# Newton's square-root steps of four layer norms moved from VectorE to GpSimd, their application left on VectorE

## The diff under test

Four norms are added to ROOTS: in each of layers 2 and 3 the second norm of sequence 1 and the third norm of sequence 0. For these, VectorE forms the seed at the end of LS instead of in LR, GpSimd runs the twelve Newton instructions at LR, and VectorE waits for them ahead of LZ.

```diff
-ROOTS = ((0, 2, 1), (0, 3, 0), (0, 3, 1), (1, 3, 0), (2, 1, 0))
+ROOTS = ((0, 2, 1), (0, 3, 0), (0, 3, 1), (1, 3, 0), (2, 1, 0), (2, 2, 1), (2, 3, 0), (3, 2, 1), (3, 3, 0))
```

## What the kernel has to compute

```python
def _layernorm(x, g, b):
    mu = jnp.mean(x, axis=-1, keepdims=True)
    var = jnp.var(x, axis=-1, keepdims=True)
    return (x - mu) * jax.lax.rsqrt(var + EPS) * g + b
...
x = _attn(ln1(x), ln1(x), a1_...) + x          # self-attention, 512 keys
x = _attn(ln2(x), context, a2_...) + x         # cross-attention, 77 keys
h = ln3(x) @ ff_w1 + ff_b1
u, gate = jnp.split(h, 2, axis=-1)
x = u * jax.nn.gelu(gate, approximate=False) @ ff_w2 + ff_b2 + x
```

## Where the time went without the edit

| what | value |
|---|---|
| time, median of 3 runs | 1022.77 us (1022.25 to 1029.54) |
| profiled execution, its time | 1025.94 us |
| profiled execution, its span | 1024.1 us |
| PE busy | 905.7 us (88%) |
| DVE busy | 658.0 us (64%) |
| ACT busy | 463.2 us (45%) |
| POOL busy | 384.9 us (38%) |
| chain that ended last | PE 66%, DVE 22%, ACT 5%, issue 5%, POOL 2% |

### Profiler output for the unedited kernel

One profiled execution on the slowest core, in us unless ns is written; L12 is line 12 of the kernel. 1 busy time (PEld: TensorE's weight loads), 2 busy tenths in 40 slices (PEclk: granted clock), 3 DMA queues, 4 the chain that ended last, 5 costly groups with the idle time before them and its releaser, 6 DMA issues.

```text
span 1024.1 us, 13864 instructions
## 1 busy us (share of the span) xinstructions
PE 905.7 (88%) x5276; PEld 547.8 (53%) x5276; DVE 658.0 (64%) x1159; ACT 463.2 (45%) x629; POOL 384.9 (38%) x324
## 2 busy tenths in 40 slices
PE   5899887778869999999999888789999999998886
PEld 2556544434535455555555686454555545556864
DVE  5868766664663766567566596647566575656953
ACT  5455454454514444545444344234445444443441
POOL 2242211110222555454555533025565454545420
PEclk9999999999978999999999899999999999998999
DMA  6000001003002000000000040000000000000000
GB/s 221 11 22 22 13 8 35 1 10 117 1 0 72 2 0 1 1 1 1 1 1 1 16 140 1 1 1 1 1 1 2 1 1 1 1 2 1 1 1 21
DMA packets 14302, 18.74 MB, mean 18 GB/s; under 512 B 1851, under 2 KB 11164, under 8 KB 14108
## 3 DMA queue, kind: packets, MB, share of 16 engines
q1 hardware_dynamic: 14236, 17.85, 5.7%
HBM read 14.58 MB, written 0.52 MB: 15 GB/s over the span
## 4 chain that ended last, share of the span: by engine, by line
PE 66%; DVE 22%; ACT 5%; issue 5%; POOL 2%; DMA 0%; SPq 0%; DVEq 0%; POOLq 0%
PE st L1045 12%; PE oacc L1061 11%; PE work L1002 5%; PE work L1019 4%; PE work L1323 3%; PE work L1009 3%; PE oacc L1082 3%; PE oacc L1300 3%; DVE mneg L1758 2%; DVE peak L1633 2%; DVE mneg L1699 2%; PE work L1166 2%; PE oacc L1312 2%; PE work L1113 2%; DVE rsum L1643 2%
## 5 line engine op out<-in xcount | busy, mean ns | idle before, releaser
L1758 DVE TENSOR_REDUCE mneg<-work 128x2 f32<-128x1024 f32 x128 | 156.1, 1222 | 97.7 <-PE work L1019 97.4
L1427 ACT ACTIVATE probs<-st 128x1024 f32<-128x1024 f32 x128 | 131.0, 1023 | 99.7 <-PE st L1045 99.7
L904 POOL TENSOR_TENSOR psum<-psum,probs 128x1024 f32<-128x1024 f32 x64 | 150.9, 2359 | 63.5 <-ACT probs L1427 59.8
L904 POOL TENSOR_TENSOR psum<-probs 128x1024 f32<-128x1024 f32 x32 | 76.2, 2381 | 198.7 <-ACT probs L1427 198.7
L1061 PE MATMUL oacc<-probs,v 128*64 128x512 f32 x512 | 137.4, 615 | 0.0
L1754 DVE TENSOR_TENSOR lo<-work,hi 128x1024 fp32r<-128x1024 f32 x32 | 39.2, 1225 | 70.0 <-ACT hi L1496 69.8
L1019 PE MATMUL work<-hi 64*128 64x512 f32 x256 | 64.1, 498 | 10.3 <-DVE lo L1754 6.3
L1699 DVE TENSOR_REDUCE mneg<-work 128x8 f32<-128x616 f32 (+4 forms) x55 | 50.9, 943 | 24.4 <-PE work L1236 13.6
L1002 PE MATMUL work<-hT,wa 128*128 128x512 f32 x128 | 65.2, 632 | 0.8 <-DVE x_res L1612 0.3
L1503 ACT ACTIVATE mrow<-work 65x512 fp32r<-65x512 f32 x32 | 19.0, 593 | 96.8 <-PE work L1028 96.8
L1485 ACT ACTIVATE probs<-work 77x1024 f32<-77x1024 f32 (+3 forms) x50 | 45.7, 926 | 36.8 <-PE work L1272 36.6
(11 more groups left out here) (230 smaller groups left out, 1916.3 us busy)
## 6 DMA issues: line engine op xcount, KB each, us to landing
kp<-k SPq DMA_DIRECT2D x32, 64.0 KB, 2.0
wa<-wts_in SPq DMA_DIRECT2D x2, 832.0 KB, 6.4
wb<-wts_in SPq DMA_DIRECT2D x1, 1344.0 KB, 11.5
rows<-rows_in SPq DMA_DIRECT2D x1, 896.0 KB, 6.7
w_l3m<-wts_in SPq DMA_DIRECT2D x1, 768.0 KB, 4.6
w_l2m<-wts_in SPq DMA_DIRECT2D x1, 768.0 KB, 4.1
ks<-k SPq DMA_DIRECT2D x32, 19.5 KB, 1.8
x_res<-x_in SPq DMA_DIRECT2D x2, 256.0 KB, 4.0
```

Source lines behind the costliest of these rows:

```text
L904: pool.tensor_tensor(total, one, probs2[:, u], ALU.add).then_inc(pair_added, 1)
L1427: act.activation(probs2[:, u], st[:, :, :], ACT.Exp, scale=HB ** -0.5).then_inc(st2_taken, 1)
L1758: dve.tensor_reduce(mneg[:, u, 0:HB + 1:HB], w[:, :, :], AX.X, ALU.max, negate=True).then_inc(work_free[it.slot], 1)
```

## Expected

VectorE was taken to set the pace around the norms; four applications each about 1.4 us later gave 5.7 us, on 1022.8 us: 1028.5 us, between 1025 and 1031.5. Chances: over 1% faster 0.02, within 1% 0.91, over 1% slower 0.07.

## Timing with the edit

Slower: a run takes 0.86% more time than it did.

| | before | after |
|---|---|---|
| time, median | 1025.92 us (13 runs, 1022.25 to 1032.17) | 1033.99 us (13 runs, 1031.74 to 1039.61) |
| profiled execution, span | 1024.1 us | 1029.9 us |
| DVE busy, instructions | 658.0 us, 1159 | 652.1 us, 1123 |
| POOL busy, instructions | 384.9 us, 324 | 394.4 us, 372 |

The changed kernel is slower: ratio 1.0086, 95% interval 1.0065 to 1.0108, which on 1025.92 us is 8.8 us (6.7 to 11.1). Thirty-six instructions and 5.9 us of busy time left VectorE, 48 instructions and 9.5 us came to GpSimd, and the time went up.

What follows compares the result with a forecast made beforehand.

Steps and rivals of the forecast that it cites:

- VectorE sets the pace: Around the four norms VectorE runs without a gap while TensorE stands 3.17 us, so its gains or losses reach the end.
- the forecast's other side: Behind the norms, buffers and TensorE's slack absorb the later application while saved VectorE instructions count: about 1022 us; no separate chance.
- The terms of the delay: Per norm: 1.78 us saved on VectorE, some 3.1 us waiting for GpSimd's root, application about 1.4 us later.
- The cost of TensorE's longer stand: Behind the 3.17 us stand, ten matmuls took 2.34 us; a longer stand may cost a little more, the range's upper part.
- The base: Time of the kernel before on which the forecast put its 5.7 us: 1022.8 us.

## Afterwards

### Why the prediction was wrong: right in direction and mechanism, but built on a low base and without the clock in its sum

**The main cause.** The changed kernel is slower (1033.99 us against 1025.92 us by the medians, ratio 1.0086) because VectorE, which sets the pace in the cross-attention of the last two layers, waits 3.07 us at each of the four norms for a root that GpSimd begins too late, and saves only 1.78 us of its own instructions there. GpSimd takes its work in the order of the common list: it multiplies a unit's probabilities first, and for that it idles 3.75 us waiting for VectorE's sums, the last 2.55 us of them with the seed of the root already there. This is shown by moving only the place of the steps: with the same steps begun as soon as the seed was there, the wait vanished and the kernel took 1017.84 us, beside 1025.01 us for the kernel before on the same chip (ratio 0.9911). With six Newton steps in place of three on GpSimd the waits grew to 6.45 us and the time to 1050.23 us.

**VectorE sets the pace, so a later application reaches the end: right.** From the statistics to the application the four norms took 1.25, 1.27, 1.28 and 1.26 us longer, and in each layer the stage that holds two of these norms (from the application of the second norm of sequence 0 to that of the third norm of sequence 1) took 3.31 us longer on the average of two traces of each kernel (116.53 to 119.84 us). Nothing behind took up the delay; the forecast's other side, slack that absorbs it and a time near 1022 us, did not happen.

**The terms of the delay: nearly right.** Forecast were a wait of some 3.1 us, 1.78 us saved and an application 1.4 us later, 5.7 us in four norms. Measured were 3.07 us, 1.78 us and 1.25 to 1.28 us later, 5.1 us in all. The seed takes 0.49 us on VectorE (590.71 to 591.20), where 0.6 had been estimated.

**The cost of TensorE's longer stand: mis-sized.** The forecast said that it "may cost a little more" and left it out of the sum. It was there and varied. At the second norm of layer 3 TensorE stood idle 3.96 us where it had stood 3.17 us. Behind the stand the granted clock was at its lower level, 0.50, in both kernels, but 3.4 us behind it the kernel before was at the upper level, and the changed kernel was still at the lower one 5.4 us behind it. The whole stretch to the next norm's application ran at 0.88 against 0.94 and took 29.10 us against 26.51 us, 2.6 us longer for a delay of 1.3 (2.2 us longer in the second traces). In layer 2 the same stretch took 28.09 us against 26.82 us in the first traces and 28.01 against 26.79 us in the second, in which TensorE had stood 3.94 us in the changed kernel: there the delay is all. With the transposes ahead of these stands issued seven times over, so that TensorE was kept at work, the stages gained 1.98 us per layer in the kernel before (116.53 to 114.55 us) and 2.51 us in the changed one (119.84 to 117.33 us). The difference, 0.53 us per layer or 1.1 us in all, is an estimate of what the change lost to the clock there; it is smaller than the 1.5 us by which the changed kernel's four stages differ among themselves (118.81 to 120.31 us). The stages as traced carry 1.5 us beyond the later application (6.6 against 5.1). Over all runs at hand, the median granted clock was 0.968 before (31 runs) and 0.962 after (17 runs), and the time followed the clock within each kernel. At one and the same clock of 0.965 the kernel before took 1026.2 to 1027.7 us (7 runs) and the changed one 1031.7 to 1034.2 us (4 runs), about 6.5 us apart by the medians: near what the stages show. That the rest of the 8 us, some 1.5 us, goes with the lower clock elsewhere is thus in keeping with the runs, but it is not shown by a stage of a trace, and its cause stays open.

**The base: too low.** The sum was put on 1022.8 us, the median of three runs that lay between 1022.25 and 1029.54 us; the execution whose trace gave the terms had itself taken 1025.94 us. Thirteen runs gave 1025.92 us, 23 others on one chip 1025.01 us and 7 on another 1023.39 us. Of the 5.5 us between forecast (1028.5) and measurement, 3.1 us are this base. The other 2.4 us are the cost of the change, 8.1 us where 5.7 had been forecast: the later application was 0.6 us less than forecast, and some 3 us came beyond it, half of them in the stages with the four norms and half not located. The range ended at 1031.5 us, 3.0 us above the forecast: room for the larger cost alone, but not for the base.

Between two marks in code that the change does not touch, two traces of the kernel before took 54.03 and 55.37 us, at granted clocks of 0.94 and 0.91. The Trainium skill, in TensorE: Matmul & The Clock Gate, "What's actually happening", says that the number of matmuls run at the low clock differs between runs of one kernel. These two traces agree with it.

Twelve dependent steps on 128x4 numbers followed each other every 0.28 us on GpSimd, nine on VectorE every 0.20 us. The Trainium skill, in GPSIMD Engine Reference, "Instruction dispatch", counts an indirect call in software for each instruction of that engine. No run here shows that call by itself.

### What to carry to other kernels

Before small dependent work is given to a helper engine, compare not only its length with what the pacing engine saves, but look at what stands ahead of it in the helper's own order: here the helper idled 3.75 us behind an operand that came late, and putting the small work into that idle time made the difference between 8 us lost and 7 us won. Look also at what the helper's other work then runs beside: its product came later, and the application beside it took 1.51 us in place of 1.11. Where the pacing engine had to wait here, its wait reached the end one to one (7.05 us per layer for 6.74 us of longer waits with six Newton steps), and TensorE's longer stand went with time lost to the lower clock at one norm and with none that showed at another. A forecast of half a per cent needs a base that is known better than that; three runs were not enough.

### What the runs showed of the hardware that was not expected

Transposes repeated into a place that already held their result kept TensorE's clock up: with 35 in place of 5 ahead of the stand, which they shortened from 3.96 to 0.70 us at a norm of layer 3, the granted clock of the stages rose from 0.93 and 0.94 to 0.97 in the changed kernel and from 0.94 to 0.99 in the kernel before, which ran in 0.9972 of its time (0.9951 to 0.9993) for more work. And clock losses wander between executions by almost as much as the whole effect studied here: up to the first norm of sequence 1 in layer 2, where the code was the same in all kernels, the trace of the kernel with six steps took 345.18 us at a granted clock of 0.93, and the seven other traces took 338.2 to 339.9 us at 0.94 to 0.95.

An instruction of VectorE can be stretched while GpSimd works. With the Newton steps begun early, the first application instruction (128x128) started at 593.32 and took 740 ns where the next took 334; it ended at 594.06, and GpSimd's product of 128x616 numbers, begun at 592.76, ended at 593.98. In the kernel before, a seed instruction on 128x4 numbers that took 0.17 us elsewhere took 1.19 us from 474.44, beside a GpSimd product that ran from 474.33 to 475.60. VectorE's reductions and subtraction beside GpSimd's Newton steps kept their 0.75 to 0.80 us. That the GpSimd product is the cause is read from these times; no run isolates it.
